# One pass over eight graphs: a new order of the second part of each pass, a new first batch, and the last scale and shift of one half on VectorE

### What does this kernel compute?

```python
# x (8, 1024, 256), adj (8, 1024, 1024) int32: 0/1, with the diagonal
def layer0(x, adj, Wq, bq, Wk, bk, Wv, bv, Wo, bo, gamma, beta):      # 8 heads of 32
    q, k, v = ((x @ W + b).reshape(b, n, H, HD) for W, b in ((Wq, bq), (Wk, bk), (Wv, bv)))
    scores = jnp.einsum('bnhd,bmhd->bhnm', q, k) * scale
    attn = jax.nn.softmax(jnp.where((adj == 0)[:, None], -jnp.inf, scores), axis=-1)
    y = jnp.einsum('bhnm,bmhd->bnhd', attn, v).reshape(b, n, d) @ Wo + bo + x
    return layernorm(y) * gamma + beta

def layer1(adj, hid, Wd, bd, Wri, bri, ..., Wnh, bnh, gamma, beta):   # mean over neighbours, then a GRU cell
    weight = mask / (jnp.sum(mask, axis=-1, keepdims=True) + EPS)     # one mask for each label 1 to 4
    agg = jnp.einsum('dbmn,bnh->bmdh', weight, hid).reshape(..., D * H)
    out = jax.nn.relu(_linear(agg, Wd, bd))
    r = jax.nn.sigmoid(_linear(out, Wri, bri) + _linear(hid, Wrh, brh))
    z = jax.nn.sigmoid(_linear(out, Wzi, bzi) + _linear(hid, Wzh, bzh))
    n = jnp.tanh(_linear(out, Wni, bni) + r * _linear(hid, Wnh, bnh))
    return layernorm((1.0 - z) * n + z * hid) * gamma + beta
```

### What does the change do?

- The 64 score tiles of the second part are interleaved with smaller pieces (one matrix product, one transposition, one quarter of the neighbour sum) in another order, on TensorE, ScalarE and VectorE alike. The waits ahead of the pieces move into the pieces.
- The pass ahead of batch 0 projects keys first, sends the first 256 queries of the first group ahead of the others, makes score tiles between its last four projections, and its loads stand in another order. Its staging buffers for the first group lie elsewhere, so the second group needn't wait for the moves of the first. The six GRU weights are loaded later.
- The masks of score tiles for the first two row blocks of the next batch (`make_bias`) are made by VectorE at the end of the first part.
- The two passes that multiply by gamma and add beta on the half finished in the first part go from GpSimd to VectorE (`q == 8` and `q == 9`).

The diff, cut (the calls of `first_tiles` and of the new second part are TensorE's; the lists of ScalarE and VectorE are reordered in the same way):

```diff
+FIRST_PARTS = [(0, 1, 0), (0, 1, 1), (0, 0, 0), (0, 0, 1), (1, 0, 0), (1, 0, 1), (1, 1, 0), (1, 1, 1)]
+FIRST_QUERIES = 2 * P
...
+        first_hi = [[area(0, 2).bitcast(F32R), area(2, 2).bitcast(F32R)], stage_hi[1]]
+        first_lo = [[area(4, 2).bitcast(F32R), area(6, 2).bitcast(F32R)], stage_lo[1]]
...
-                for k in "qkv":
+                for k in "qk":
                     sp.dma_start(w0[k][:, :, :], a["W" + k].rearrange("(c p) n -> p c n", p=P)).then_inc(const_in, 16)
                 sp.dma_start(cols[:, :, :], a["columns"]).then_inc(const_in, 16)
                 sp.dma_start(xT[:, :, :], a["xT"][0].rearrange("(c p) n -> p c n", p=P)).then_inc(const_in, 16)
+                for i in range(2):
+                    sp.dma_start(adj_n[i][:, :], a["adj"][0, i * P:(i + 1) * P, :]).then_inc(s[f"adjn_in{i}"], 16)
+                sp.dma_start(w0["v"][:, :, :], a["Wv"].rearrange("(c p) n -> p c n", p=P)).then_inc(s["wv_in"], 16)
...
+                def first_loads():
+
+                    move_part(0, 1)
+                    move_part(0, 0, slice(0, FIRST_QUERIES), "stack_first")
+                    move_part(0, 0, slice(FIRST_QUERIES, N))
+                    load_adj(0, 2)
+                    move_part(1, 0, slice(0, HALF))
+                    move_part(1, 0, slice(HALF, N))
+                    move_part(1, 1)
+                    load_adj(0, 3)
+                    load_adjT(0, 0)
+                    load_adj(0, 4)
+                    load_setup()
+                    load_adjT(0, 1)
+                    load_adj(0, 5)
+                    for i in range(2, 4):
+                        load_adjT(0, i)
+                    load_adj(0, 6)
+                    for i in range(4, 6):
+                        load_adjT(0, i)
+                    load_adj(0, 7)
+                    load_late()
+                    for i in range(6, NT):
+                        load_adjT(0, i)
+                    sp.wait_ge(s["setup_made"], 6)
+                    for i in range(3):
+                        sp.dma_start(bo_rows[i:i + 1, :], bo_parts[:, i, :]).then_inc(s["bo_in"], 16)
...
+                def first_tiles():
+
+                    for i in range(4):
+                        project(0, i)
+                    score_tiles(1)
+                    for i in range(4, 8):
+                        project(0, i)
+                        score_tiles(1)
+                    pe.wait_ge(s["wv_in"], 16)
+                    for i in range(4):
+                        values(0, i)
+                        score_tiles(1)
+                    score_tiles(27)
+                    pe.wait_ge(s["setup_in"], 16 * N_SETUP)
+                    pe.wait_ge(s["vals_sb"], 4)
...
+                    values(n, 1)
+                    values(n, 2)
+                    score_tiles(2)
+                    values(n, 3)
+                    neighbours(0, 1, 0, 0)
+                    score_tiles(2)
+                    neighbours(0, 1, 1, 0)
+                    neighbours(0, 0, 0, 0)
+                    score_tiles(1)
+                    neighbours(0, 0, 1, 0)
+                    score_tiles(1)
+                    neighbours(0, 0, 0, 1)
+                    score_tiles(2)
+                    neighbours(0, 0, 0, 2)
+                    score_tiles(1)
+                    neighbours(0, 1, 0, 1)
+                    score_tiles(1)
+                    neighbours(0, 1, 0, 2)
+                    neighbours(0, 0, 1, 1)
+                    neighbours(0, 0, 1, 2)
+                    score_tiles(2)
+                    neighbours(0, 1, 1, 1)
+                    neighbours(0, 1, 1, 2)
+                    turn_x1(0, 0)
+                    score_tiles(1)
+                    turn_x1(0, 1)
+                    score_tiles(2)
+                    neighbours(1, 0, 0, 0)
+                    neighbours(1, 0, 1, 0)
+                    score_tiles(2)
+                    neighbours(1, 0, 0, 1)
+                    score_tiles(1)
+                    neighbours(1, 0, 1, 1)
+                    score_tiles(1)
+                    neighbours(1, 0, 0, 2)
+                    score_tiles(1)
+                    neighbours(1, 0, 1, 2)
+                    score_tiles(1)
+                    neighbours(1, 1, 0, 0)
+                    neighbours(1, 1, 1, 0)
+                    score_tiles(1)
+                    neighbours(1, 1, 0, 1)
+                    neighbours(1, 1, 1, 1)
+                    score_tiles(2)
+                    neighbours(1, 1, 0, 2)
+                    neighbours(1, 1, 1, 2)
+                    score_tiles(2)
+                    dense(0, 0)
+                    score_tiles(2)
+                    reset_x(0)
+                    score_tiles(1)
+                    dense(0, 1)
+                    score_tiles(2)
+                    hidden(0)
+                    reset_out(0)
+                    new_out(0)
+                    score_tiles(1)
+                    update_x(0)
+                    update_out(0)
+                    score_tiles(2)
+                    reset_x(1)
+                    score_tiles(1)
+                    hidden(1)
+                    score_tiles(1)
+                    reset_out(1)
+                    score_tiles(1)
+                    new_out(1)
+                    score_tiles(1)
+                    update_x(1)
+                    score_tiles(1)
+                    update_out(1)
+                    score_tiles(1)
+                    turn_x1(1, 0)
+                    turn_x1(1, 1)
+                    score_tiles(1)
+                    dense(1, 0)
+                    finish_first()
+                    score_tiles(2)
+                    dense(1, 1)
+                    score_tiles(1)
+                    reset_x(2)
+                    score_tiles(1)
+                    reset_out(2)
+                    hidden(2)
+                    score_tiles(2)
+                    new_out(2)
+                    score_tiles(2)
+                    reset_x(3)
+                    score_tiles(1)
+                    turn_shift(0)
+                    update_x(2)
+                    score_tiles(1)
+                    hidden(3)
+                    score_tiles(1)
+                    update_out(2)
+                    score_tiles(2)
+                    new_out(3)
+                    score_tiles(1)
+                    update_x(3)
+                    score_tiles(2)
+                    reset_out(3)
+                    score_tiles(1)
+                    update_out(3)
+                    score_tiles(2)
                     turn_shift(1)
...
+                def make_bias(t):
+
+                    dve.wait_ge(s[f"adjn_in{t % 2}"], up(f"adjn_in{t % 2}", 16 * (t // 2 + 1)))
+                    if t >= BIAS_SLOTS:
+                        dve.wait_ge(s["score_sb"], up("score_sb", LAST_USE[t - BIAS_SLOTS] + 1))
+                    elif update:
+                        dve.wait_ge(s["score_sb"], up("score_sb", 0))
+                    dve.tensor_scalar(bias[t % BIAS_SLOTS][:, :], adj_n[t % 2][:, :], 0.0, NOEDGE,
+                                      ALU.is_equal, ALU.mult).then_inc(s["bias_made"], 1)
...
+                            if before and q == 8:
+                                dve.wait_ge(s["fin_normed"], up("fin_normed", 4))
+                                dve.tensor_tensor(final[:, :, :], final[:, :, :], bc(row["g1"][:, :], [P, 4, D]), ALU.mult).then_inc(s["fin_scaled"], 1)
+                            if before and q == 9:
+                                dve.wait_ge(s["fin_scaled"], up("fin_scaled", 1))
+                                dve.tensor_tensor(final[:, :, :], final[:, :, :], bc(row["b1"][:, :], [P, 4, D]), ALU.add).then_inc(s["fin_made"], 1)
...
+                            if more_to_come and q >= QUARTERS * NT - 2 * BIAS_AHEAD and q % 2 == 1:
+                                make_bias((q - QUARTERS * NT) // 2 + BIAS_AHEAD)
...
+                    if not (mh == 1 and before and f == 0):
+                        pool.wait_ge(s["fin_normed"], up("fin_normed", 4 * (f + 1)))
+                        pool.tensor_tensor(final[:, :, :], final[:, :, :], bc(row["g1"][:, :], [P, 4, D]), ALU.mult).then_inc(s["fin_scaled"], 1)
+                        pool.wait_ge(s["fin_scaled"], up("fin_scaled", f + 1))
+                        pool.tensor_tensor(final[:, :, :], final[:, :, :], bc(row["b1"][:, :], [P, 4, D]), ALU.add).then_inc(s["fin_made"], 1)
```

More of the change, by code:

```diff
@@ L279, in programs @@
             past = {} if general else raised(b + 1, max(0, b))
+            parts = [(i // 4, i // 2 % 2, i % 2) for i in range(8)] if update else FIRST_PARTS
+            to_hi, to_lo = (stage_hi, stage_lo) if update else (first_hi, first_lo)
             def up(name, n):
@@ L385, in phase_b @@
                     if not update:
[L386 to L408, removed]
+                        first_loads()
+                    else:
+                        for i in range(2, 4):
```

(178 more changed lines are left out.)

406 lines of the change are left out of this document (139 added, 267 removed).

### What did one profiled run look like?

One profiled execution on the slowest core, in us unless ns is written; L12 is line 12 of the kernel. 1 busy time (PEld: TensorE's weight loads), 2 busy tenths in 40 slices (PEclk: granted clock), 3 DMA queues, 4 the chain that ended last, 5 costly groups with the idle time before them and its releaser, 6 DMA issues. The chain is left out here.

```text
span 2002.7 us, 21809 instructions
## 1 busy us (share of the span) xinstructions
PE 1781.3 (89%) x7373; PEld 834.2 (42%) x7373; DVE 1642.5 (82%) x2442; ACT 1361.8 (68%) x2005; POOL 234.2 (12%) x174
## 2 busy tenths in 40 slices
PE   5579998899988999889998999989998899988995
PEld 3233354334543354433543345433544335443342
DVE  3688988898878988889887988789888898879923
ACT  2587758766777758777587766877587765877611
POOL 0000020120210120120201202012101202012012
PEclk8557999999999999999999999989999999999997
DMA  6322342134312343124420344223431244201000
GB/s 181 106 92 80 90 127 95 41 94 98 128 53 82 92 106 110 37 86 94 127 90 17 108 94 126 73 81 79 101 121 43 71 105 121 95 22 49 16 22 22
DMA packets 70644, 169.03 MB, mean 84 GB/s; under 512 B 14129, under 2 KB 26482, under 8 KB 70514
## 3 DMA queue, kind: packets, MB, share of 16 engines
q1 hardware_dynamic: 66050, 150.83, 26.2%
q0 software_dynamic: 4480, 16.78, 2.2%
HBM read 99.89 MB, written 17.33 MB: 59 GB/s over the span
## 5 line engine op out<-in xcount | busy, mean ns | idle before, releaser
L911 ACT ACTIVATE scores<-scores,negmax 128x1024 f32<-128x1024 f32 x512 | 586.0, 1145 | 258.5 <-DVE negmax L1186 257.3
L1186 DVE CUSTOM_DVE_ANT_0 scores<-SP,bias 128x1024 f32<-128x1024 f32 x512 | 615.6, 1221 | 141.1 <-PE SP L463 102.7
L1147 DVE TENSOR_TENSOR ground<-ground,edge 128x1024 f32<-128x1024 f32 x512 | 621.2, 1266 | 46.2 <-ACT ground L889 45.3
L889 ACT ACTIVATE ground<-SP 128x1024 f32<-128x1024 f32 x512 | 496.8, 1026 | 209.8 <-PE SP L564 205.4
L463 PE MATMUL SP<-kst,qst 96*128 96x512 f32 x1024 | 443.8, 528 | 105.1 <-DVE negmax L1186 92.7
L564 PE MATMUL SP<-qst,kst 97*128 97x512 f32 x1024 | 369.7, 468 | 13.0 <-ACT ground L889 12.1
L463 PEld LDWEIGHTS SP<-kst,qst 96*128 96x128 f32 x1024 | 192.3, 206 | 307.7 <-DVE negmax L1186 193.2
L587 PE MATMUL GB<-ground,vals 128*32 128x512 f32 x2048 | 281.5, 623 | 15.7 <-DVE ground L1147 15.0
L564 PEld LDWEIGHTS SP<-qst,kst 97*128 97x128 f32 x1024 | 173.2, 197 | 251.3 <-ACT ground L889 200.6
L1406 POOL TENSOR_SCALAR small<-mv 128x4 f32<-128x4 f32 x16 | 9.7, 606 | 911.1 <-DVE mv L1087 911.1
L1428 POOL TENSOR_SCALAR small<-mv 128x4 f32<-128x4 f32 x16 | 4.1, 259 | 788.9 <-DVE mv L1126 788.9
(11 more groups left out here) (125 smaller groups left out, 1862.8 us busy)
## 6 DMA issues: line engine op xcount, KB each, us to landing
adj_n<-in_adj SPq DMA_DIRECT2D x64, 512.0 KB, 3.9
kst<-adj_t SPq DMA_DIRECT2D x128, 128.0 KB, 2.4
turned<-in_adjT SPq DMA_DIRECT2D x32, 512.0 KB, 3.8
qst<-scores SPq DMA_DIRECT2D x96, 128.0 KB, 2.4
xT<-in_xT SPq DMA_DIRECT2D x8, 1024.0 KB, 8.1
kst<-x1c SPq DMA_DIRECT2D x64, 128.0 KB, 2.4
qst<-final SPq DMA_DIRECT2D x128, 64.0 KB, 2.0
adj_t<-in_adjT SPq DMA_DIRECT2D x16, 512.0 KB, 4.5
```

What stands on the lines that cost most here:

```text
L889: act.activation(probs[q % PSLOTS][:, 2 * hp:2 * hp + 2, :], SP[p % 2][:, :].rearrange("p (h n) -> p h n", h=2), ACT.Exp).then_inc(s["prob ...
L911: act.activation(scores[u % SLOTS][:, :], scores[u % SLOTS][:, :], ACT.Exp, scale=-1.0, bias=negmax[:, h, t:t + 1], accum_out=rowsum[:, h, ...
L1147: dve.tensor_tensor(tile, tile, bc(edge[:, t, j % NH * HALF:(j % NH + 1) * HALF], [P, 2, HALF]), ALU.min).then_inc(s["prob_masked"], 1)
L1186: dve.tensor_tensor_reduce(out=scores[u % SLOTS][:, :], in0=SP[ring(u) % 2][:, :], in1=bias[t % BIAS_SLOTS][:, :], scale=-1.0, scalar=-NEG ...
```

### How long did it take before?

| | |
|---|---|
| time, median of 3 runs | 2004.66 us (2004.6 to 2005.19) |
| the profiled execution | 2004.37 us, span 2002.7 us |
| PE busy | 1781.3 us (89%) |
| VectorE (DVE) busy | 1642.5 us (82%) |
| ScalarE (ACT) busy | 1361.8 us (68%) |
| GpSimd (POOL) busy | 234.2 us (12%) |
| pass ahead of batch 0 | 0 to about 164 us |
| first part of a batch, second part of a batch | about 116 us, about 118 us |
| second part of the last batch, with the end | 1915 to 2002.7 us |

### What was expected?

TensorE was taken to bound the first part, no engine the second; 2004.7 - 9 (pass ahead of batch 0) + 7 (first parts) - 28 (second parts) = 1975 us, 8 times in 10 between 1945 and 1998 us.

### Did it help?

Run time went down by 3.8%.

The changed kernel takes 1928.74 us (1927.79 to 1930.56, 4 runs) against 2004.63 us for the kernel before beside it. The ratio is 0.9624 (95% interval 0.9608 to 0.9639). That is 76 us less; the forecast was 29 or 30 us less.

A forecast was written before the change was run, and what follows sets the result against it.

The forecast's parts named there:

- The second part: Seven second parts: small units spread over the score tiles take back about a quarter of TensorE's 15 us waits, 28 us less.
- The first part: Seven first parts: masks, gamma and beta add 3.9 us to VectorE, which has 9.6 us slack; 1 us each, 7 us more.
- The pass ahead of batch 0: Before batch 0: four more tiles fit the adjacency gap, 5.6 us, plus some 3 us earlier start; about 9 us less.
- The last batch: Last batch's second part: it has no score tiles and stays as it is.
- The way to a slower kernel that was named: Each batch: pieces right before users, VectorE's extra work reaches TensorE, 2.5 us lost; about 2013 us; slower by over 0.2%: 0.12.

### Why was the prediction wrong?

The direction was right, and so was the place. The size was not: 1975 us, with a range of 1945 to 1998 us, was forecast, and 1928.74 us was measured. The main cause is the new order of the second part (the stretch from the first to the last of the 64 score tiles of the next batch): alone it takes 58.5 us off the seven second parts, by less idle time and by a clock that no longer falls there. Four terms were summed, and none came out at its size. The first two below were too pessimistic, by 42 and by 15 us; the other two were too hopeful, by 6 and by 5 us, and that hid a part of the miss.

- **The second part: 28 us less were forecast, 69.5 us were measured in the trace.** The prediction read 15 us of idle TensorE in each of seven second parts and gave a quarter of it, 4 us, to the new order. That share of the idle time was near: with the new order and neither of the two small moves (the masks of the next batch's first two row blocks made ahead, gamma and beta on VectorE) idle TensorE went from 13.0 to 8.0 us in a second part. What failed is what it put at nothing. First, the clock: behind such waits it falls, and four matmuls of 1.88 us took 3.65 us behind a wait of 2.77 us. With the new order TensorE's work in a second part takes 118.5 us and not 122.1 us, at a granted clock of 1.00 where it had been 0.97: 3.6 us in each, about 25 us in seven, of which the next first part loses some again (below). Second, the masks made ahead were counted as a burden on the first part only, and they are work taken off the second. With the new order but neither small move, the second parts took 885.0 us (943.5 before): 58.5 us are the order's. With the masks ahead they took 873.6 us: 11.4 us are the masks'. With the old order put back only in the half that holds the GRU they took 927.7 us, so most of the gain, 53.7 us, needs the new order there.

- **The first part (the scores and values between two second parts): 7 us more were forecast, 8.1 us less were measured.** The step that failed is that the two passes that multiply by gamma and add beta, moved from GpSimd to VectorE, and the masks would cost 1 us net in each batch. It looked at what arrives at VectorE and not at what GpSimd's passes had done to it. With the two passes back on GpSimd and all else as changed, four masking passes beside them took 8.44 us and not 4.7 us, TensorE waited 1.57 us, and the kernel took 1941.29 us, 12.6 us more than the changed one. On VectorE the two passes take 2.44 us. The trace of the kernel before had the sign of it, the longest of 512 masking passes (3.4 us where the median is 1.2 us):

```profile
L1147 DVE TENSOR_TENSOR ground<-ground,edge x512: 1172/1216/3401, 164.6 to 1892.3; 128x1024 f32<-128x1024 f32 x171
```

  The masks added to the first part cost it nothing that the traces show (704.9 us for the seven without them, 703.5 us with them). What does cost it is the new order, 5 us: with neither small move the first parts took 704.9 us, and 699.8 us before. In the changed kernel TensorE waits 3.2 us at their start for the shift that VectorE rounds, and not 0.7 us, and the granted clock of the 20 us there is 0.74 and not 0.83. With the old order in the GRU half these are 0.8 us and 0.83 again, and the first parts took 4.2 us less.

- **The pass ahead of batch 0: 9 us less were forecast, 3.3 us were measured.** Three other kernels with the new pass end it at 155.3 to 156.0 us and three with the old one at 158.6 to 161.3 us, so the gain is uncertain by some 2 us; it is below the forecast in each pairing. The gap in which score tiles stood still did shrink as forecast: the 13th score pass starts at 68.8 us, 10.2 us earlier than before (79.0 us), though the moves into the stacks are 72 DMAs now and were 60 before, not 72 in both. From there to the last pass it then takes 88.4 us where it had taken 81.5 us, both at half clock:

```profile
68.80:157.20 88.40, 63.00 (x115) 28.62 (x114) 71.86 (x127) 69.12 (x118) 0.00 (x0) 0.50 0.29 98
```

```profile
79.00:160.50 81.50, 60.32 (x103) 25.31 (x101) 71.65 (x126) 69.03 (x119) 0.00 (x0) 0.50 0.19 65
```

  So the step that failed is that nothing behind the gap would change. Part of it is seen: the products that prepare the biases stood in the gap before and took 1.03 and 0.95 us there (four and eight matmuls); now they stand among the tiles, take 1.91 and 1.71 us at 1.2 GHz, and VectorE waits 2.33 us behind them. In all, VectorE's waits in this stretch grew from 4.8 to 9.1 us for TensorE's score tiles and from 5.1 to 7.2 us for ScalarE's exponentials; what sets the latter is open.

- **The last batch: no change was forecast, 5.5 us more were measured.** It has no score tiles, and its pieces follow one another in an order made for tiles between them. The neighbour sums took 26 us (24 before), and from the first product with `Wd` to the end it took 79.7 us (76.0). With the old order in the GRU half alone it was 26 and 76.4 us, so about 3.3 us belong to the order of the GRU; the 2 us of the neighbour sums are read from the trace only. There only 4 matmuls, not 8, can run before TensorE waits for the second half of the norm, and the granted clock falls to 0.66 for 10 us, where it stayed at 1.00; the next 12 matmuls take 4.60 us. TensorE's timeline and its clock in the changed kernel:

```profile
1821.85 1.84 PE L713 MATMUL GB<-edge,x 128*128 128x512 bf16 x4 [3.15 <-DVE x L1282]
1824.99 4.60 PE L713 MATMUL GB<-edge,x 128*128 128x512 bf16 x12 [1.30 <-DVE x L1282]
```

```profile
1820.00:1830.00 10.00, 6.85 (x19) 2.36 (x20) 4.65 (x11) 0.00 (x0) 8.20 (x6) 0.66 0.01 2
```

The way to a slower kernel that was named, pieces right before their users and VectorE's extra passes reaching TensorE, did not outweigh the gain. A new order can lose, though: in the old order, with some of VectorE's passes split or moved by a tile, the kernel took 2024.29 us against 2004.44 us.

### What carries over to other kernels?

Here no engine is full in the second part and all wait for one another in turn, and one wait could not be priced by its length. Taken away alone, by an earlier copy on ScalarE, a wait of 2.77 us brought nothing (2007.17 against 2004.14 us), while lists reordered together on three engines brought 58.5 us in seven second parts and gave back 5 us in the first parts and 5 us at the end. Whether the new list of one engine alone would have gained was not tried. Add to TensorE's idle time what its clock takes behind it, and count a pass that is moved at both ends: what the place it leaves gains, and what it had done to its neighbour. Before leaving an elementwise pass on GpSimd because it "costs nothing there", look at the longest duration of VectorE's passes beside it.

### What was not expected of the hardware?

- With gamma and beta on GpSimd, its two passes of 2.63 and 3.24 us stretched four of VectorE's masking passes from 4.7 to 8.44 us in all.
- The same happens in the changed kernel at a new place. GpSimd's gamma pass for the other half now meets a mask pass, which takes 1.93 us where its median is 0.69 us, once in each of seven batches:

```profile
L1292 DVE TENSOR_SCALAR bias<-adj_n x64: 676/686/1937, 22.4 to 1693.9; 128x1024 bf16<-128x1024 int32 x64
```

```profile
1692.94 2.36 POOL L1610 TENSOR_TENSOR final<-final,row_g 128x1024 f32<-128x1024 f32 x1 [2.76 <-DVE final L1243]
```

  In the kernel before the longest of these 64 passes took 0.695 us. What that costs the whole was not tried.
- The granted clock had fallen to 1.2 GHz behind waits of TensorE of only 1.9 to 2.9 us, in three kernels with the old GRU order. In the kernel with the earlier copy on ScalarE it stayed at 2.4 GHz behind one of 2.57 us, and behind one of 1.92 us ahead of the very product that took 3.45 us behind 1.91 us in the kernel before. So the length of a single wait doesn't tell.
